# Attention and sign-matrix kernel: a reordered set-up, sixteen places for turned keys, and queries copied by ScalarE

### What does this kernel compute?

```python
def block(x, ctx, Wq, bq, Wk, bk, sign, scale):      # x 32x56x512, ctx 32x1500x512, float32
    n = layernorm(x)
    Q = n @ Wq.T + bq
    K = ctx @ Wk.T + bk
    p = softmax(Q @ K.T / sqrt(512))                 # 56x1500 for each of 32 batches
    x = x + p @ ctx
    return x + (layernorm(x) @ sign) * softplus(scale)
```

### What does the change do?

The weights are loaded in halves and the four quarters of their product are summed at once in four PSUM banks, so that the first half can be used before the second is there. The two bias products with the weights become multiply-adds on VectorE, whose results one small and one wide matmul with ones sum over the partitions. The biases and the scale are loaded as rows from ScalarE's queue and turned by small matmuls. Four copies of wqk all go to ScalarE. The first step's keys are turned in three thirds, each as soon as it has landed, and its queries come in two halves, each with its own copies; the first step's row constants and the split of the signs come later. The two large clears of PSUM are gone. `turned` has 16 places instead of 8, and 10 pieces instead of 8 are turned ahead of a step's scores. All ten query copies of a step are made by ScalarE (four before), none by VectorE (six before), eight of the ten after the copies of the probabilities. Some tiles share memory with others: `result` is `x1n`, so the wait for the last store stands before the normalisation.

```diff
-SLOTS = 8
+AHEAD = 10
...
-        turned = sb("turned", [128, SLOTS, 2, KT_N, QUAD])
+        turned = sb("turned", [128, J, 2, KT_N, QUAD])
         wk = keys[1][:, 0, 0:C, :]
         wq = keys[1][:, 1, 0:C, :]
-        signs = keys[1][:, 0, KPG:KPG + C, :]
+        signs = keys[1][:, 1, KT_N - C:KT_N, :]
...
+        cprod = probs[:, 0:D // 128, :].rearrange("p k c -> p (k c)")
         probsT = sb("probsT", [128, KT_N, R])
+        acc_k = probs[:, C:2 * C, :].rearrange("p k c -> p (k c)")
+        acc_q = probs[:, 2 * C:3 * C, :].rearrange("p k c -> p (k c)")
+        b_rows = (probsT[0:1, 0:6, :].rearrange("p k r -> p (k r)")[:, 0:D],
+                  probsT[0:1, 6:12, :].rearrange("p k r -> p (k r)")[:, 0:D])
         x1 = sb("x1", [128, D])
         x1n = sb("x1n", [128, D])
+        result = x1n
...
-            sp.dma_start(wk, Wk.rearrange("(p c) x -> p c x", c=C)).then_inc(wk_loaded, 16)
-            sp.dma_start(bqc[:], bq.rearrange("(p c) -> p c", c=C)).then_inc(b_loaded, 16)
-            sp.dma_start(bkc[:], bk.rearrange("(p c) -> p c", c=C)).then_inc(b_loaded, 16)
-            sp.dma_start(wq, Wq.rearrange("(p c) x -> p c x", c=C)).then_inc(wq_loaded, 16)
-            sp.dma_start(gain_in[:], scale.rearrange("(a b) -> a b", a=1)).then_inc(gain_loaded, 16)
+            for i in range(2):
+                part = slice(i * C // 2, (i + 1) * C // 2)
+                sp.dma_start(wk[:, part, :], Wk.rearrange("(p c) x -> p c x", c=C)[:, part, :]).then_inc(w_loaded[i], 16)
+                sp.dma_start(wq[:, part, :], Wq.rearrange("(p c) x -> p c x", c=C)[:, part, :]).then_inc(w_loaded[i], 16)
             sp.wait_ge(x_zeroed, 2)
             load_x(0, x_norm, x_norm_loaded)
+            for g in range(GROUPS):
+                load_keys(0, 0, g, loaded=first_loaded[g])
             load_x(0, x_res, x_res_loaded)
-            for g in range(GROUPS):
-                load_keys(0, 0, g)
             sp.dma_start(signs, sign.rearrange("(c p) o -> p c o", p=128)).then_inc(sign_loaded, 16)
             sp.wait_ge(xn_ready, 1)
             load_x(1, x_norm, x_norm_loaded)
             sp.wait_ge(setup_mm, C)
+            sp.wait_ge(acc_k_ready, C)
+            sp.wait_ge(acc_q_ready, C)
+            load_keys(1, 1, 0)
+            load_keys(1, 1, 1)
+            load_keys(1, 1, 2, bs=(0,))
             sp.wait_ge(signs_split, 1)
-            for g in range(GROUPS):
-                load_keys(1, 1, g)
+            load_keys(1, 1, 2, bs=(1,))
...
+            def q_spread_half(half, spread):
+                cs = slice(half * C // 2, (half + 1) * C // 2)
+                for i in (0, 2):
+                    f = (i + 2) % QUADS
+                    copy(qT[QUAD * i:QUAD * (i + 2), 2, cs, :, :],
+                         qT[QUAD * f:QUAD * (f + 2), 0, cs, :, :]).then_inc(spread, 1)
+                for s in (1, 3):
+                    for i in range(QUADS):
+                        f = (i + s) % QUADS
+                        copy(qT[QUAD * i:QUAD * (i + 1), s, cs, :, :],
+                             qT[QUAD * f:QUAD * (f + 1), 0, cs, :, :]).then_inc(spread, 1)
+            def q_spread_two(p):
                 act.wait_ge(q_copied, p + 1)
-                for i in range(QUADS):
-                    f = (i + 1) % QUADS
-                    copy(qT[QUAD * i:QUAD * (i + 1), 1, :, :, :],
-                         qT[QUAD * f:QUAD * (f + 1), 0, :, :, :]).then_inc(q_spread_act, 1)
+                for i in (0, 2):
+                    f = (i + 2) % QUADS
+                    copy(qT[QUAD * i:QUAD * (i + 2), 2, :, :, :],
+                         qT[QUAD * f:QUAD * (f + 2), 0, :, :, :]).then_inc(q_spread_act, 1)
+            def q_spread_odd(p):
+                for s in (1, 3):
+                    for i in range(QUADS):
+                        f = (i + s) % QUADS
+                        copy(qT[QUAD * i:QUAD * (i + 1), s, :, :, :],
+                             qT[QUAD * f:QUAD * (f + 1), 0, :, :, :]).then_inc(q_spread_act, 1)
...
+            for n, b in ((0, bq), (1, bk)):
+                act.dma_start(b_rows[n], b.rearrange("(a x) -> a x", a=1)).then_inc(b_loaded, 16)
+            act.dma_start(gain_in[:], scale.rearrange("(a b) -> a b", a=1)).then_inc(b_loaded, 16)
             act.wait_ge(gabs_ready, 1)
             nc.scalar.activation(gexp[:], gabs[:], ACT.Exp, scale=-1.0).then_inc(gexp_ready, 1)
             act.wait_ge(gexp_ready, 1)
             nc.scalar.activation(glog[:], gexp[:], ACT.Ln, bias=1.0).then_inc(glog_ready, 1)
-            for xc in (0, 2):
+            nc.scalar.activation(unused[:], gabs[:], ACT.Exp, scale=-1.0)
+            x_copy(0)
+            for xc in range(C):
                 act.wait_ge(setup_mm, xc + 1)
-                nc.scalar.activation(wqk[:, xc, :], scores[:, xc, :], ACT.Copy, scale=SCALE).then_inc(wqk_act, 1)
-            x_copy(0)
+                nc.scalar.activation(wqk[:, xc, :], scores[:, xc, :], ACT.Copy, scale=SCALE).then_inc(wqk_copied, 1)
+            act.wait_ge(q_half_copied, 1)
+            q_spread_half(0, q_half_spread)
+            act.wait_ge(q_copied, 1)
+            q_spread_half(1, q_spread_act)
             act.wait_ge(sign_loaded, 16)
             copy(signs_high[:, :, :], signs).then_inc(signs_high_ready, 1)
...
-                    q_spread(p + 1)
+                    q_spread_two(p + 1)
                 for g in range(GROUPS):
                     probs_copy(p, g)
+                if not is_last(p):
+                    q_spread_odd(p + 1)
...
-                if not (is_first(p) and j < SLOTS):
-                    dve.wait_ge(turned_used, p * J + (j - SLOTS + 1))
+                if not is_first(p):
...
+            def turn_third(g, j, done):
+                ks = slice(KPG * g, KPG * (g + 1))
+                for b in range(2):
+                    mm = nc.vector.transpose(turned[:, j, b, ks, :], keys[0][:, b, ks, QUAD * j:QUAD * (j + 1)])
+                mm.then_inc(done, 1)
...
+            def add_bias(half, copied):
+                cs = slice(half * C // 2, (half + 1) * C // 2)
+                nc.vector.tensor_tensor(
+                    qT[:, 0, cs, :, :].rearrange("p c b t -> p c (b t)"),
+                    (bank_c, attended)[half][:, 0:C * 2 * T].rearrange("p (c n) -> p c n", c=C)[:, cs, :],
+                    qbias[:, cs].rearrange("p (c o) -> p c o", o=1).to_broadcast([128, C // 2, 2 * T]),
+                    ALU.add).then_inc(copied, 1)
+            def c_column(p, par, early=False):
                 dve.wait_ge(xn_ready, p + 1)
+                if not early:
+                    dve.wait_ge(probsT_full, (p - 1) * GROUPS)
...
-            def q_spread(p):
-                dve.wait_ge(q_copied, p + 1)
-                for i in (0, 2):
-                    f = (i + 2) % QUADS
-                    nc.vector.tensor_copy(qT[QUAD * i:QUAD * (i + 2), 2, :, :, :],
-                                          qT[QUAD * f:QUAD * (f + 2), 0, :, :, :]).then_inc(q_spread_dve, 1)
-                for i in range(QUADS):
-                    f = (i + 3) % QUADS
-                    nc.vector.tensor_copy(qT[QUAD * i:QUAD * (i + 1), 3, :, :, :],
-                                          qT[QUAD * f:QUAD * (f + 1), 0, :, :, :]).then_inc(q_spread_dve, 1)
...
+                    dve.wait_ge(out_stored, p * 32)
...
-            dve.wait_ge(b_loaded, 32)
-            nc.vector.tensor_tensor(bprod[:], bqc[:], bkc[:], ALU.mult).then_inc(bprod_ready, 1)
-            dve.wait_ge(consts_ready, 4)
-            for dc in range(C):
-                nc.vector.tensor_scalar(bkrep[:, dc, :], ones[:], bkc[:, dc:dc + 1], None,
-                                        ALU.mult).then_inc(brep_ready, 1)
-            dve.wait_ge(bprod_ready, 1)
-            nc.vector.reduce_sum(bsum[:], bprod[:], AX_X).then_inc(bsum_ready, 1)
-            x_stats(0)
-            dve.wait_ge(xstat_ready, 1)
-            x_aggregate(0)
+            dve.wait_ge(smalls_full, 1)
+            nc.vector.tensor_copy(smalls[:], bank_b[:, 0:2 * C + 1]).then_inc(smalls_copied, 1)
+            dve.wait_ge(smalls_copied, 1)
+            nc.vector.scalar_tensor_tensor(out=gabs[:], in0=gain, scalar=-1.0, in1=gain,
+                                           op0=ALU.mult, op1=ALU.max).then_inc(gabs_ready, 1)
+            nc.vector.tensor_tensor(bprod[:], bqc, bkc, ALU.mult).then_inc(bprod_ready, 1)
+            def accumulate(acc, w, b, c, ready):
+                if c == 0:
+                    nc.vector.tensor_scalar(acc, w[:, c, :], b[:, c:c + 1], None, ALU.mult).then_inc(ready, 1)
+                else:
+                    dve.wait_ge(ready, c)
+                    nc.vector.scalar_tensor_tensor(out=acc, in0=w[:, c, :], scalar=b[:, c:c + 1], in1=acc,
+                                                   op0=ALU.mult, op1=ALU.add).then_inc(ready, 1)
+            for i in range(2):
+                dve.wait_ge(w_loaded[i], 32)
+                for c in range(i * C // 2, (i + 1) * C // 2):
```

(220 more changed lines are left out.)

22 lines of the change are left out of this document (10 added, 12 removed).

### Where does the old version spend its time?

One profiled execution on the slowest core, in us unless ns is written; L12 is line 12 of the kernel. 1 busy time (PEld: TensorE's weight loads), 2 busy tenths in 40 slices (PEclk: granted clock), 3 DMA queues, 4 the chain that ended last, 5 costly groups with the idle time before them and its releaser, 6 DMA issues.

```text
span 545.8 us, 14404 instructions
## 1 busy us (share of the span) xinstructions
PE 523.1 (96%) x6014; PEld 295.8 (54%) x6014; DVE 399.7 (73%) x658; ACT 118.7 (22%) x248; POOL 25.5 (5%) x75
## 2 busy tenths in 40 slices
PE   8975899999999999999999999999999999999996
PEld 7443526546464646556464646456464736465444
DVE  1149768878878788978878787978878787887622
ACT  0130411305050312304050412204050402213030
POOL 1000000000000000000000000000000000000000
PEclk7896989999999999999999999999999999999999
DMA  8915647291937557391928466491919375580000
GB/s 297 410 36 227 254 186 312 97 407 31 376 127 309 194 220 291 121 390 27 419 82 327 168 248 264 148 364 54 424 51 366 129 284 230 187 310 17 20 18 17
DMA packets 21683, 115.15 MB, mean 211 GB/s; under 512 B 3231, under 2 KB 3231, under 8 KB 9119
## 3 DMA queue, kind: packets, MB, share of 16 engines
q1 hardware_dynamic: 21660, 114.81, 54.4%
HBM read 111.13 MB, written 3.67 MB: 210 GB/s over the span
## 4 chain that ended last, share of the span: by engine, by line
PE 93%; ACT 2%; DVE 2%; DMA 1%; issue 1%; SPq 0%; POOLq 0%; POOL 0%; ACTq 0%
PE scores L637 32%; PE attended L621 31%; PE bank_c L598 11%; PE bank_a L647 3%; PE bank_a L648 3%; PE bank_a L651 3%; PE scores L678 3%; PE scores L608 2%; ACT xnT L308 2%; PE bank_a L583 2%; PE bank_b L608 1%; PE attended L666 1%; PE bank_c L670 1%; DMA bkc<-in_L_xattn_bk 1%; DVE signs_low L517 0%
## 5 line engine op out<-in xcount | busy, mean ns | idle before, releaser
L372 DVE STREAM_TRANSPOSE turned<-keys 128x768 f32<-128x768 f32 x256 | 235.4, 954 | 41.7 <-PE scores L637 38.2
L637 PE MATMUL scores<-turned,qT 32*56 32x384 f32 (+1 forms) x4096 | 177.8, 486 | 7.8 <-DVE turned L372 7.8
L621 PE MATMUL attended<-keys,probsT 125*56 125x512 f32 x768 | 169.9, 599 | 2.4 <-ACT probsT L308 2.4
L637 PEld LDWEIGHTS scores<-turned,qT 32*56 32x56 f32 x4096 | 94.5, 126 | 93.0 <-issue 43.1
L621 PEld LDWEIGHTS attended<-keys,probsT 125*56 125x56 f32 x768 | 51.4, 131 | 108.6 <-issue 104.4
L308 ACT ACTIVATE xnT<-bank_a 128x480 f32<-128x480 f32 x16 | 9.1, 570 | 321.5 <-PE bank_a L583 321.5
L598 PE MATMUL bank_c<-xnT,wqk 128*128 128x112 f32 x512 | 61.2, 278 | 4.9 <-ACT xnT L308 4.9
L598 PEld LDWEIGHTS bank_c<-xnT,wqk 128*128 128x128 f32 x512 | 58.4, 192 | 8.5 <-ACT xnT L308 7.5
L308 ACT ACTIVATE qT<-qT 32x448 f32<-32x448 f32 x64 | 36.8, 576 | 21.3 <-DVE qT L405 20.1
L423 DVE TENSOR_REDUCE gmax<-scores 120x4 f32<-120x1536 f32 x16 | 28.1, 1757 | 17.2 <-PE scores L637 17.2
L324 ACT ACTIVATE probs<-scores,ebias 120x512 f32<-120x512 f32 x48 | 32.4, 683 | 13.2 <-DVE ebias L430 13.2
(11 more groups left out here) (76 smaller groups left out, 303.9 us busy)
## 6 DMA issues: line engine op xcount, KB each, us to landing
keys<-in_ctx SPq DMA_DIRECT2D x95, 1024.0 KB, 8.0
x_norm<-in_x SPq DMA_DIRECT2D x32, 112.0 KB
x_res<-in_x SPq DMA_DIRECT2D x32, 112.0 KB
out<-result SPq DMA_DIRECT2D x32, 112.0 KB
keys<-in_L_xattn_Wk SPq DMA_DIRECT2D x1, 1024.0 KB, 4.9
keys<-in_L_xattn_Wq SPq DMA_DIRECT2D x1, 1024.0 KB, 7.2
keys<-in_L_ffn_sign SPq DMA_DIRECT2D x1, 1024.0 KB, 22.4
keys<-in_ctx SPq DMA_DIRECT2D x1, 896.0 KB
```

Of the source, the lines that this page charges most:

```text
L372: nc.vector.transpose(turned[:, j % SLOTS, :, :, :].rearrange("p b k c -> p (b k) c"), keys[par][:, :, :, QUAD * j:QUAD * (j + 1)].rearran ...
L621: mm = pe.matmul(attended[b * HALF:b * HALF + T, :], probsT[0:Q, k, b * HALF:b * HALF + T], keys[par][0:Q, b, k, :], start=(k == 0), stop= ...
L637: mm = pe.matmul(columns[b * HALF:b * HALF + T, :, 0:n], qT[rows, (j - i) % QUADS, j // QUADS, b, :], turned[rows, j % SLOTS, b, :, 0:n], ...
```

### What were the times without the change?

| What | Before |
|---|---|
| Median of three executions | 547.47 us |
| Profiled execution, its own time | 547.56 us |
| Its span in the profile | 545.8 us |
| TensorE matmuls busy | 523.1 us (96%) |
| TensorE weight loads busy | 295.8 us (54%) |
| VectorE busy | 399.7 us (73%) |
| ScalarE busy | 118.7 us (22%) |
| GpSimd busy | 25.5 us (5%) |
| DMA | 115.15 MB, mean 211 GB/s |

### What was expected?

The prediction took TensorE to bound the steady state and VectorE to be the set-up's chain after the weight product. First scores ending 17.5 us earlier plus 1 us in the first step gave 547.5 - 18.5 = 529 us, range 523 to 535.

### What happened to the run time?

Faster: a run takes 3.9% less time than it did.

The changed kernel took 525.85 us (median of four executions, 525.36 to 526.69); the kernel before took 547.55 us beside it (545.8 to 547.68). The ratio is 0.9612, 95% interval 0.9588 to 0.9636. The profiled execution, the slowest of the four, took 526.69 us with a span of 524.9 us, 20.9 us less than before.

What follows compares the result with a forecast made beforehand.

Steps and rivals of the forecast that it cites:

- 18.5 us: Set-up and first step: first scores end 17.5 us earlier, and the first probabilities' copies save another 1 us.
- nothing of the other fifteen steps: Steps 1 to 15: no gain counted, as TensorE was busy 99.25 of 100 us at full clock.
- turning in small pieces costs 6.3 us a third: Set-up on VectorE: turning the first keys in 96 smaller pieces takes 19 us, about 6.3 us a third.
- the weight product starts at 8.5 us and ends at 22.5 us: Set-up on TensorE: starts at about 8.5 us instead of 19.8 us, with the first halves there; ends about 22.5 us.
- a smaller risk: Set-up: the clock, granted at 0.60 in one stretch, could make the weight product end up to 6 us later.
- VectorE is the chain of the set-up from 24 to 37.5 us: Set-up: second third and bias additions from 24 to 31 us, last third to 37.5 us; scores start about 31.5 us.
- One microsecond: First step: the probabilities' copies wait for two query copies instead of four, another 1 us gained.
- The keys of the second step: Step 1: keys loaded from 22 us, last piece near 48 us, turned during the first attention product at no cost.
- removes waits that TensorE hardly has: Steady steps: turning ten pieces ahead instead of eight removes waits TensorE hardly has; nothing counted for steps 1 to 15.
- The other side: Late query copies and residual delay each step's scores over 1.3 us, eating the 18.5 us in 15 steps: about 549 us.

### Why was the prediction right, and where its sum was not?

The forecast was 529 us, in a range of 523 to 535 us, and faster; measured were 525.85 us. The main cause is the one that it named, the set-up: TensorE no longer does the two bias products ahead of the weight product, and the first keys are turned while TensorE is busy with the weights, so that the first scores ended 12.5 us earlier (47.72 instead of 60.18 us). But the sum was put together wrongly: 18.5 us were expected of the set-up with the first step, and nothing of the other fifteen steps. The traces give 15.3 us for the first and 5.6 us for the second. That the total still came out within about 3 us is luck: one term was 3.2 us too large and the other 5.6 us too small.

**The main cause, with its number.** Of the 12.5 us by which the first scores ended earlier, 5.3 us are there at the end of the weight product (33.75 to 28.50 us). The other 7.2 us come behind it, where TensorE had waited for VectorE: 4.1 us less between the weight product and the scores (12.74 to 8.66 us), and scores of 10.56 us instead of 13.69 us, since the pieces were turned in time. Both halves were tested. With TensorE work like that of the bias products put back, the weight product started 11.1 us later and ended 9.0 us later, and the kernel took 536.62 us, 10.8 us more. With the first keys turned only after the queries the kernel took 531.19 us, 5.3 us more. Not tested by itself is what left VectorE's queue ahead of the turning: six query copies, the next step's normalisation and row constant, and the split of the signs (2.21 us) stood in the chain there from 39.4 to 45.5 us and come elsewhere now.

Two smaller parts were tested as well. With the steps' turning put back to eight pieces ahead the kernel took 531.0 us: 5.2 us. With the copies of the first step shared between two engines again, four of them ahead of the probabilities' copies, it took 529.57 us: 3.7 us. The late turning and these two make 14.2 us. The change brought the start of the weight product forward by 7.7 us; at the price of the run with the bias work, 10.8/11.1, that is 7.5 us, and the four make 21.7 us. That this meets the measured gain, 547.55 - 525.85 = 21.7 us, exactly is luck. By the end of the weight product in the traces that part is 5.3 us and not 7.5 us, and by the ratios to the kernel before the late turning is 5.9 us, the eight pieces ahead 5.6 us and the shared copies 4.2 us. Each was also taken alone, and executions of one kernel differ by up to 3 us.

**Right: turning in small pieces costs 6.3 us a third.** The first third took 6.28 us in the trace. But that thirds are needed was never argued: with sixteen whole pieces, started when all the first keys were there, the kernel took 526.63 us.

**Wrong: the weight product starts at 8.5 us and ends at 22.5 us.** It started at 12.0 us and ended at 28.5 us. The prediction let the landing of the first halves of the weights set the start, and put nothing for the tiny matmuls ahead of it: sixteen records with one row and one column took 3.89 us, 0.24 us each, and two more for the scale 0.4 us; 2.0 us of warming matmuls followed. The halves of the weights were not what TensorE waited for (half a weight landed 5.5 to 6.5 us after its issue, by the medians, and the last of them was issued at 2.15 us). The product itself ran its first loads 0.86 us apart and later ones 0.43 us apart, so it took 16.3 us with the transposes between, not 14 us. A clock at the lower of its two levels had been named as a smaller risk, of up to 6 us, and by this spacing it came in part: with the bias work put back, which kept TensorE busy for 12.4 us ahead of it, the first 24 records took 10.30 us instead of 12.43 us, 2.1 us less.

**Wrong: VectorE is the chain of the set-up from 24 to 37.5 us.** It was in the chain only for about 5 us, around the bias additions (29.55 to 34.69 us); otherwise TensorE was. Scores started at 37.16 us, not 31.5 us, and ended at 47.7 us, not 42.5 us: 12.5 us earlier than before instead of 17.5 us. (From 60.2 to 42.5 us would be 17.7 us.)

**Partly missed: the first step.** One microsecond was expected from two query copies instead of four ahead of the probabilities' copies. The idle stretch did shrink by 1.1 us (2.39 to 1.29 us), but the attention product behind it also fell from 12.21 to 10.51 us, the length that it has in all later steps: 2.8 us together. The keys of the second step, expected to be loaded from 22 us at no cost, were asked for from 28.5 us; VectorE waited 3.8 us for them, and that step's scores took 10.79 us instead of 10.56 us.

**Wrong: ten pieces ahead instead of eight "removes waits that TensorE hardly has".** The step trusted a busy share of 99.25 of 100 us. The share does not show these waits: it was 99.33 after, and yet each step was 0.4 us shorter. The weight loads show the wait: 0.60 and 0.64 us ahead of the last two pieces, where 0.16 us is normal. With eight pieces ahead put back both waits were there again. The Trainium skill, page "Perfetto Trace Analysis", section "Identifying the Most-Contended Engine", warns that the busy time of matmuls is a poor measure of how close a kernel is to its bound, because matmuls are pipelined; this trace agrees, with 99.25 against 99.33 for steps of 30.44 and 30.03 us.

**The other side did not come.** The feared case was that eight late query copies on ScalarE, or the residual behind ten pieces, delay each step's scores by over 1.3 us. In a step whose scores start at 276.53 us, the eight copies end at 271.6 us. The residual starts at 276.75 us, with six pieces left; the last is done at 284.0 us, about 2 us before TensorE is at it.

### What carries over to other kernels?

In a kernel whose main loop is full, look for gains ahead of the loop, where TensorE work put in front of the first product, which then started 11.1 us later, cost the kernel 10.8 us; but price tiny matmuls from a trace, not by their size (0.24 us for a record with one column here). A busy share of 99% does not say that TensorE waits for nothing: look at the idle time in front of each group of weight loads, and at whether the last pieces of a product are ready in time. When an engine's order is changed, price also what stands behind the moved work: turning the first keys late cost 1.7 us on the scores and as much again or more through the next layer norm (2.53 us of idle time, and 1.6 us on the product behind it).

### What was not expected of the hardware?

An idle stretch of TensorE of 2.4 to 2.5 us ahead of the first attention product cost 1.7 us again in the product behind it in two of three traces (12.21 us), and nothing in the third (10.51 us). In a fourth, with the first keys turned late, 2.53 us of idle time ahead of a query product were followed by 5.45 us instead of 3.83 us. With 1.29 us idle the attention product took 10.51 us in the changed kernel and in the ones with eight pieces ahead and with whole pieces early or late. This fits the kernel with shared copies in all steps, whose profiled execution took 526.99 us and four others 529.21 to 530.07 us; those four were not traced, so that they paid this cost is not shown. One trace can miss a cost that most executions pay.

In the changed kernel's trace the granted clock (third number from the end) stands at 1.00 from 10 to 20 us:

```profile
10.00:20.00 10.00, 10.00 (x23) 5.44 (x24) 9.68 (x33) 3.17 (x5) 1.50 (x2) 1.00 1.02 424
```

In its timeline the weight loads of the weight product are yet 0.86 us apart until 16.3 us, and about 0.43 us after:

```profile
14.57 0.34 PEld L759 LDWEIGHTS scores<-keys 128*128 128x128 f32 x1 [0.52 <-issue]
15.43 0.34 PEld L759 LDWEIGHTS scores<-keys 128*128 128x128 f32 x1 [0.52 <-issue]
16.28 0.24 PEld L759 LDWEIGHTS scores<-keys 128*128 128x128 f32 x1 [0.52 <-issue]
...
17.19 0.19 PEld L759 LDWEIGHTS scores<-keys 128*128 128x128 f32 x1 [0.24 <-issue]
17.62 0.19 PEld L759 LDWEIGHTS scores<-keys 128*128 128x128 f32 x1 [0.24 <-issue]
```

Three other traces with the same TensorE instructions up to there show 0.75 to 0.78 in this stretch, with the product's first 24 records in 11.57 to 11.99 us, against 12.63 us here; two more show 1.00 and took 10.96 and 10.97 us. So the reading does not order them, and the same set-up differs by up to 1.7 us from one execution to the next. The Trainium skill, page "TensorE: Matmul & The Clock Gate", in the caveats on clock events under "Seeing it yourself", says that such events in a trace have been seen to be unreliable; this trace agrees, as the spacing halved at a constant reading. The spacing of equal weight loads was the safer sign here.
